# One load of 513 columns in place of two shifted loads, and the order of the last vector work of the first phase

## What was changed

The two loads of 512 columns become one load of 513 columns into a wider `b_X` (pitch 514); the token is columns 1 to 512 and its predecessor columns 0 to 511. The difference goes into a buffer of its own, `b_D`, in the place of `b_XS`. In the last stage of the first phase, convolution half 1 and `fk` move ahead of `diff(0)`, and the four transposes of `fk` on PE (with their copies on ACT) run after groups 21, 22, 23 and 23 instead of 20 to 23.

```diff
--- before.py
+++ after.py
@@ -186,8 +186,8 @@
     a_junk, o = at("a_junk", [128, 2, C], BF16, o)
     a_xnb, r3 = at("a_xnb", [128, 4, C], BF16, o)
     o = r2
-    b_X, o = at("b_X", [128, H, 512], BF16, o)
-    b_XS, o = at("b_XS", [128, H, 512], BF16, o)
+    b_X, o = at("b_X", [128, H, 514], BF16, o)
+    b_D, o = at("b_D", [128, H, 512], BF16, o)
     b_fq, o = at("b_fq", [128, 2, H, 128], BF16, o)
     b_eq, o = at("b_eq", [128, H, 128], BF16, o)
     assert o <= r3
@@ -322,8 +322,7 @@
         else:
             e.wait_ge(SM["dv_xr"], 2 * st)
         e.wait_ge(SM["d_sxn"], 16 * (st + 1))
-        e.dma_start(out=b_X[:], in_=xn_sp[:, :, 512 * st + 2:512 * st + 514]).then_inc(SM["d_X"], 16)
-        e.dma_start(out=b_XS[:], in_=xn_sp[:, :, 512 * st + 1:512 * st + 513]).then_inc(SM["d_X"], 16)
+        e.dma_start(out=b_X[:, :, 0:513], in_=xn_sp[:, :, 512 * st + 1:512 * st + 514]).then_inc(SM["d_X"], 16)
 
     def sync_prog(e):
         def load_x(r):
@@ -524,8 +523,10 @@
                     v_tiles(st, (g - 9) // 2)
                 if st + 1 < NST and g in (16, 17, 19, 21):
                     xn_tiles(st + 1, (16, 17, 19, 21).index(g))
-                if st + 1 == NST and g >= 20:
-                    fk_tiles(st, g - 20)
+                if st + 1 == NST and g >= 21:
+                    fk_tiles(st, g - 21)
+                    if g == 23:
+                        fk_tiles(st, 3)
 
         def free_bank(n):
             if n < 3:
@@ -728,8 +729,10 @@
                     t_out(t_v(st, (g - 9) // 2), a_vt[:, (g - 9) // 2, :, 0:128])
                 if st + 1 < NST and g in (16, 17, 19, 21):
                     xn_out(st + 1, (16, 17, 19, 21).index(g))
-                if st + 1 == NST and g >= 20:
-                    fk_out(st, g - 20)
+                if st + 1 == NST and g >= 21:
+                    fk_out(st, g - 21)
+                    if g == 23:
+                        fk_out(st, 3)
                 if st + 2 < NST and g in (20, 23):
                     sums(4 * st + (8 if g == 20 else 9))
 
@@ -905,15 +908,15 @@
             e.tensor_tensor(fl, fl, top, ALU.add).then_inc(SM["dv_fk"], 1)
 
         def conv_done(st):
-            return 2 * st + 2 if st < NST - 1 else 2 * st + 1
+            return 2 * st + 2
 
         def diff(st, q):
             if not due("diff", st, q, NST):
                 return
             if q == 0:
-                e.wait_ge(SM["d_X"], 32 * (st + 1))
-            mix_n[q] = own(e.tensor_tensor(b_X[:, 2 * q:2 * q + 2, :], b_X[:, 2 * q:2 * q + 2, :], b_XS[:, 2 * q:2 * q + 2, :],
-                                           ALU.subtract))
+                e.wait_ge(SM["d_X"], 16 * (st + 1))
+            mix_n[q] = own(e.tensor_tensor(b_D[:, 2 * q:2 * q + 2, :], b_X[:, 2 * q:2 * q + 2, 1:513],
+                                           b_X[:, 2 * q:2 * q + 2, 0:512], ALU.subtract))
 
         def mix_k(st, h):
             if not due("mix_k", st, h, NST):
@@ -926,7 +929,7 @@
                     e.wait_ge(SM["pe_d"], RING[("K", st - 1, 7)] + 1)
             if h % 2 == 0:
                 after(mix_n[h // 2])
-            inst = e.tensor_scalar(b_xk[:, h, :], b_X[:, h, :], s_muk[:, h:h + 1], None, ALU.mult)
+            inst = e.tensor_scalar(b_xk[:, h, :], b_D[:, h, :], s_muk[:, h:h + 1], None, ALU.mult)
             if h % 4 == 3:
                 inst.then_inc(SM["dv_mk"], 1)
 
@@ -934,7 +937,7 @@
             if not due("sum_k", st, q, NST):
                 return
             e.wait_ge(SM["dv_mk"], 2 * st + q + 1)
-            e.tensor_tensor(b_xk[:, 4 * q:4 * q + 4, :], b_xk[:, 4 * q:4 * q + 4, :], b_XS[:, 4 * q:4 * q + 4, :],
+            e.tensor_tensor(b_xk[:, 4 * q:4 * q + 4, :], b_xk[:, 4 * q:4 * q + 4, :], b_X[:, 4 * q:4 * q + 4, 0:512],
                             ALU.add).then_inc(SM["dv_xk"], 1)
 
         def mix_r(st, h):
@@ -946,7 +949,7 @@
                     e.wait_ge(SM["d_sxn"], 16 * NST)
                 else:
                     e.wait_ge(SM["pe_d"], RING[("R", 4 * st - 1, 1)] + 1)
-            inst = e.tensor_scalar(b_xr[:, h, :], b_X[:, h, :], s_mur[:, h:h + 1], None, ALU.mult)
+            inst = e.tensor_scalar(b_xr[:, h, :], b_D[:, h, :], s_mur[:, h:h + 1], None, ALU.mult)
             if h % 4 == 3:
                 inst.then_inc(SM["dv_mr"], 1)
 
@@ -954,7 +957,7 @@
             if not due("sum_r", st, q, NST):
                 return
             e.wait_ge(SM["dv_mr"], 2 * st + q + 1)
-            e.tensor_tensor(b_xr[:, 4 * q:4 * q + 4, :], b_xr[:, 4 * q:4 * q + 4, :], b_XS[:, 4 * q:4 * q + 4, :],
+            e.tensor_tensor(b_xr[:, 4 * q:4 * q + 4, :], b_xr[:, 4 * q:4 * q + 4, :], b_X[:, 4 * q:4 * q + 4, 0:512],
                             ALU.add).then_inc(SM["dv_xr"], 1)
 
         made, added = [0], [0]
@@ -980,6 +983,9 @@
             if nxt:
                 norm(2 * st + 3)
             else:
+                e.wait_ge(SM["dv_conv"], 2 * st + 1)
+                conv(st, 1, 0, 7)
+                fk(st)
                 e.wait_ge(SM["d_c"], 48)
                 for q in range(4):
                     diff(0, q)
@@ -987,8 +993,7 @@
                     mix_k(0, h)
                 sum_k(0, 0)
                 sum_k(0, 1)
-                fk(st)
-                e.wait_ge(SM["dv_fk"], NST)
+                break
             e.wait_ge(SM["dv_conv"], 2 * st + 1)
             conv(st, 1, 0, 7)
```

## The program it belongs to

```python
xn = layernorm(x)
# attention part: softmax over 14 power-of-two offsets, a causal 7-tap convolution of v, linear attention
q, k, v = split(xn @ Wqkv)
conv    = depthwise_conv7(v)                       # causal, per channel
fk, fq  = elu(k) + 1, elu(q) + 1
low     = (fq @ (fk^T v)) / (fq . sum(fk) + 1e-6)  # fk^T v is summed over all tokens
attn    = (softmax_at_offsets(q, k, v) + conv + low) @ Wo
# channel mixing: every token is mixed with the token before it
x_prev  = shift_by_one(xn)
xr = mu_r * xn + (1 - mu_r) * x_prev               # = mu_r * (xn - x_prev) + x_prev
xk = mu_k * xn + (1 - mu_k) * x_prev
ffn = sigmoid(xr @ Wr^T) * (relu(xk @ Wk^T)**2 @ Wv^T)
y = x + xn + attn + ffn                            # as the kernel sums it
```

## The kernel as it stood

| what | value |
|---|---|
| time, median of 3 runs | 1106.58 us (1106.08 to 1110.12) |
| profiled execution: its own time / span of its slowest core (core 3) | 1110.51 us / 1109.0 us |
| spans of the eight cores | 1095.3 to 1109.0 us |
| busy: PE / DVE / ACT / POOL | 1034.9 / 809.5 / 708.6 / 85.9 us |
| DMA moved | 180.54 MB in 83868 packets |
| chain that ended last: PE / DMA / DVE | 76% / 13% / 4% |
| of it, DMA b_XS<-xn_sp | 5% |

### Profiler output for the unedited kernel

One profiled execution on the slowest core, in us unless ns is written; L12 is line 12 of the kernel. 1 busy time (PEld: TensorE's weight loads), 2 busy tenths in 40 slices (PEclk: granted clock), 3 DMA queues, 4 the chain that ended last, 5 costly groups with the idle time before them and its releaser, 6 DMA issues.

```text
span 1109.0 us, 24782 instructions; the slowest of 8 cores (1095.3 to 1109.0 us)
## 1 busy us (share of the span) xinstructions
PE 1034.9 (93%) x7696; PEld 588.7 (53%) x7696; DVE 809.5 (73%) x1777; ACT 708.6 (64%) x1140; POOL 85.9 (8%) x119
## 2 busy tenths in 40 slices
PE   2789999999999998879999999999999999999996
PEld 1345555445455554445555555556566566556653
DVE  2746786959696958668688687687787787687664
ACT  5457777677777654635756656657667667657651
POOL 2002122020212011000000000000000000000000
PEclk9899999999999999889999999999999999999998
DMA  8999999756855399953734835645745745845430
GB/s 180 177 193 201 203 167 239 123 149 119 167 147 125 101 171 203 267 154 102 166 126 146 213 119 164 184 139 179 215 143 174 219 144 173 218 131 185 144 106 39
DMA packets 83868, 180.54 MB, mean 163 GB/s; under 512 B 7840, under 2 KB 30368, under 8 KB 83744
## 3 DMA queue, kind: packets, MB, share of 16 engines
q1 hardware_dynamic: 57712, 105.49, 33.7%
q0 software_dynamic: 26032, 73.47, 31.3%
HBM read 134.84 MB, written 58.79 MB: 175 GB/s over the span
## 4 chain that ended last, share of the span: by engine, by line
PE 76%; DMA 13%; DVE 4%; issue 3%; ACT 2%; SPq 1%; POOL 0%; DVEq 0%; ACTq 0%; POOLq 0%
PE PS L636 35%; PE PS L516 23%; PE PS L580 6%; DMA b_XS<-xn_sp 5%; DMA a_wpk<-wqkv 4%; PE PS L562 3%; PE PS L557 3%; DMA b_vf<-v_sp 2%; PE PS L471 1%; PE PS L489 1%; PE PS L480 1%; PE PS L591 1%; PE PS L497 1%; PE PS L600 1%; DMA cv_sp<-a_cv 1%
## 5 line engine op out<-in xcount | busy, mean ns | idle before, releaser
L778 ACT ACTIVATE b_e<-PS,s_con 128x512 bf16<-128x512 f32 (+1 forms) x368 | 220.6, 632 | 113.8 <-PE PS L562 106.0
L516 PE MATMUL PS<-a_xf,a_wpk 128*128 128x512 bf16 x512 | 121.1, 391 | 12.9 <-DMA a_wpk<-wqkv 10.8
L636 PE MATMUL PS<-b_wo,b_hf 128*128 128x512 bf16 x512 | 124.1, 387 | 6.8 <-DVE b_r L1117 5.4
L636 PE MATMUL PS<-s_wv,b_ka 128*128 128x512 bf16 x512 | 120.7, 379 | 3.4 <-DVE b_r L1117 3.0
L636 PE MATMUL PS<-s_wr,b_xr 128*128 128x512 bf16 x512 | 121.6, 381 | 0.8 <-ACT b_r L800 0.4
L636 PE MATMUL PS<-b_xk,s_wk 128*128 128x512 bf16 x512 | 119.9, 379 | 0.2
L516 PE MATMUL PS<-a_xf,a_wpv 128*128 128x512 bf16 x512 | 117.2, 383 | 2.9 <-DMA a_wpv<-wqkv 1.5
L890 DVE TENSOR_TENSOR a_cv<-a_cv,a_tmp 128x2048 bf16<-128x2048 bf16 x96 | 117.0, 1219 | 3.1 <-DVE a_cv L890 3.1
L516 PE MATMUL PS<-a_xf,a_wpq 128*128 128x512 bf16 x512 | 117.9, 381 | 0.0
L868 DVE TENSOR_SCALAR a_tmp<-a_vh,s_cw 128x512 bf16<-128x512 bf16 x384 | 110.2, 354 | 6.1
L516 PEld LDWEIGHTS PS<-a_xf,a_wpk 128*128 128x128 bf16 x512 | 49.9, 100 | 70.4 <-issue 20.6
(11 more groups left out here) (101 smaller groups left out, 1777.8 us busy)
## 6 DMA issues: line engine op xcount, KB each, us to landing
b_x<-x SPq DMA_DIRECT2D x32, 512.0 KB, 7.3
y<-b_x POOLq DMA_DIRECT2D x32, 512.0 KB, 2.9
b_vf<-v_sp SPq DMA_DIRECT2D x40, 258.0 KB, 6.2
a_x<-x SPq DMA_DIRECT2D x20, 512.0 KB, 10.5
b_kf<-k_sp SPq DMA_DIRECT2D x40, 256.0 KB, 5.3
v_sp<-a_vt POOLq DMA_DIRECT2D x8, 1032.0 KB, 10.3
b_vn<-v_sp SPq DMA_DIRECT2D x32, 258.0 KB, 4.8
xn_sp<-a_xf POOLq DMA_DIRECT2D x8, 1024.0 KB, 19.2
```

Of the source, the lines that this page charges most:

```text
L516: last = e.matmul(bank(n % 3), wp[:, kc, 128 * m:128 * (m + 1)], a_xf[st % 2][:, kc, :], start=(kc == 0), stop=(kc == 7), skip_group_check ...
L636: last = e.matmul(bank(n % 3), lhs, rhs, start=(kc == 0), stop=(kc == 7), skip_group_check=True)
L778: e.activation(dst, src, AF.Exp, bias=s_con[:, 0:1], scale=SCL).then_inc(SM["ac_e"], 1)
```

## Measured

The edit hardly moved the run time (-0.43%).

| | before | changed |
|---|---|---|
| median | 1109.73 us (1104.36 to 1120.7, 20 runs) | 1106.62 us (1098.51 to 1275.24, 20 runs) |
| ratio, 95% interval | | 0.9957 [0.9936, 0.9978] |
| profiled execution / slowest core's span | 1110.51 / 1109.0 us (core 3) | 1110.45 / 1108.9 us (core 0) |
| DMA packets / moved | 83868 / 180.54 MB | 75548 / 172.17 MB |

The profiled executions took the same time, so the place of the change has to be read by itself.

A forecast was written before the change was run, and what follows sets the result against it. At the seam between the phases the prediction took PE to wait for DVE, and DVE for loads, with PE not the limit. Gains of 2.6 + 5.4 + 1.7 = 9.7 us gave a forecast of 1097 us, range 1090 to 1104.

The forecast's parts named there:

- 2.6 us up to the first key matmul: At the phase seam, stage 0's sums end near 438.6 us, so the first key matmul, before at 441.28, starts 2.6 us earlier.
- 5.4 us for PE's idle time: PE's 5.38 us idle, while DVE waits 6.78 us for stage 1's second load, was to go.
- 1.7 us for the slow matmuls behind it: The eight matmuls behind PE's idle time, taking 3.57 us, were to give back 1.7 us, being slow only after the wait.
- the reorder fills DVE's idle time before stage 0's differences: The second convolution half (15.5 us) was to fill DVE's 9.95 us wait for stage 0's second load after the first half.
- stage 1's load goes out some 10 us earlier: Store and stage 1's load were to leave some 10 us earlier, the load landing near 471 us, when DVE asks.
- The way to a slower kernel: Odd-column subtraction at half rate: 28 in later stages add about 17 us, about 1114 us; slower by over 0.5%: chance 0.07.
- the later stages give nothing: In the stages after the seam PE is busy nearly throughout, so no gain was counted there.

## Afterwards

### Why the prediction was wrong

The direction was right; the gain was half of the forecast (4.8 of 9.7 us, ratio 0.9957 [0.9936, 0.9978]), and the time of 1106.62 us lies above the range of 1090 to 1104. Part of that is the base: the forecast started from 1106.58 us, the median of three runs, and 20 runs of the same kernel gave 1109.73, 3.2 us more. The main cause: the moved convolution half had a wait of its own. It overwrites half of `a_cv`, and the store of what stood there was still in flight, 24.58 us on its way on the slowest core. On all eight cores DVE waited 3.7 to 5.6 us for it, and the first key matmul came 7.1 us later than before (48.8 against 41.7 us from the start of the last stage's first convolution half, called the common start below; medians of eight cores). With a buffer of its own for that half the wait was gone, the figure was 43.0, and the kernel took 0.9924 [0.9895, 0.9952] of the time before, where the changed kernel beside it took 0.995 [0.9924, 0.9976]. The forecast was a sum of three terms, 2.6 us up to the first key matmul, 5.4 us for PE's idle time and 1.7 us for the slow matmuls behind it. In the medians of eight cores the first came as a loss of 7.1 us; the other two came as gains of 5.4 and 2.4.

Point by point:

- That the reorder fills DVE's idle time before stage 0's differences, and the first key matmul starts 2.6 us earlier: failed. The step costed the moved work by its length (15.5 us forecast, 15.8 measured) and left out what it waits for. The wait stood in the source, in `conv`: its first tap waits for the store of the previous stage's same half. Before the change nobody saw it, because the half started some 42 us after the store had been issued, at 433 against 391 us, and the store took 28.5; in the new place DVE asked for the buffer 19.4 us after the store had been issued, at 417.75 against 398.36.
- The base of that step was also one core's. The idle time of 9.95 us was that of the slowest core; in the same execution the other seven had from none to 10.9, and the first key matmul came at 40.6 to 46.6 us after the common start, on three cores already at the 40.6 that the single load alone gave. Against the median of 41.7, the new order could not win even without the wait: with it gone, the matmul came at 43.0. The sum of lengths itself was good: from the start of the slowest core's half it gave 43.4.
- That stage 1's load goes out some 10 us earlier, so that DVE's wait of 6.78 us and PE's of 5.38 go, and the eight matmuls behind run at full speed: the waits went, and the matmuls took 1.89 us instead of 3.57. The reason was wrong. On the slowest core the load was issued 65.4 us after the common start in the changed kernel (467.85 less 402.44) and 63.6 before (458.84 less 395.25), and in the medians of eight cores 64.0 and 60.6: later, not earlier. The step let the store in front of the load leave with the end of the moved half; but in GpSimd's program that store stands behind the last store of `q`, and it left 14 us after the half had ended (453.19 against 438.9). The load arrived in time because it is one load instead of two: with the new order and two loads six of eight cores still waited 1.2 to 5.3 us for the second one, and the kernel was 5.8 us slower than before (1.0053 [1.0026, 1.008]). With the single load and the old order no core waited for a load of stage 0 or 1, and the kernel took 0.9913 [0.9879, 0.9947] of the time before, 9.6 us less. That this is the gain forecast for both parts together is luck: the forecast gave 2.6 us of it to the order.
- The way to a slower kernel, the subtraction at half rate because one operand starts on an odd column, did not happen. The rows of the differences, before and after (duration in ns, least, median, largest):

```profile
L915 DVE TENSOR_TENSOR b_X<-b_X,b_XS x32: 681/684/694, 420.5 to 981.0; 128x1024 bf16<-128x1024 bf16 x32
```

```profile
L918 DVE TENSOR_TENSOR b_D<-b_X x32: 683/686/689, 443.6 to 981.0; 128x1024 bf16<-128x1024 bf16 x32
```

- That the later stages give nothing: right. From the third group of output matmuls to the end it took 606.3 us before and 606.1 after, though each later stage loads half as many bytes of tokens.

So the change is the sum of a gain and a loss: the single load alone wins 9.6 us, the order alone loses 5.8, and together they won 4.8 and, measured beside the two, 5.5 us.

That the profiled executions took the same time, 1110.51 and 1110.45 us, says nothing of this: the last stage's convolution began at 395.7 to 402.4 us in the changed kernel's profile and at 391.1 to 397.1 in the other. The same changed kernel began it at 385.4 to 391.6 us when it was profiled again, so that shift is not the kernel's.

How the store came to take 24.58 us was not tried. The Trainium skill, "DMA: Bandwidth & Descriptors", section "Queues, rings and completion order", says that each DMA engine takes turns, packet by packet, between the queue rows that have work for it. The trace agrees so far that transfers of two issuing engines were slow together: the 1 MB store that GpSimd had issued just before took 24.4 us, its weight load just behind 28.9, and two loads of 256 KB that SP issued then 23.2 in the median. How much of the 24.58 us is the place in GpSimd's queue, and how much the amount in flight, stays open.

### What to carry to other kernels

Before work is moved into another engine's idle time, list everything that the moved work waits for, the store that frees its output buffer above all: a wait that was met long before at the old place shows in no row of the old profile. A store that is to go out earlier must also be looked up in the program of the engine that issues it, for what stands in front of it there. Read the idle time that is to be filled on all cores, not on the slowest alone, and ask whether another part of the same change removes it already. When a change has two parts, run each by itself: here one part held the whole gain and the other gave half of it back.

### What the runs showed of the hardware that had not been expected

- The bf16 subtraction of 128 x 1024 elements took 686 ns with one operand one column (2 bytes) off, and 684 ns with both aligned. The Trainium skill, "VectorE: DVE Perf Modes", section "Mode 2×_1P", asks for 4-byte alignment for two results per cycle; the measurement, the same time either way, differs from that, and agrees with the Trainium skill, "Vector Engine (DVE) Microarchitecture Reference", section "5.1 Performance modes", by which 4-byte alignment makes no difference.
- One load of rows of 1026 bytes landed sooner in the median than either of the pair of loads of 1024 that it replaced; since the pair was in flight together, this does not tell the price of the row length alone. To landing, in us (least, median, largest), the changed kernel's load on core 0, and then the first and the second load of the kernel before on the same core:

```profile
DMA to landing us min/median/max: 8.0/8.6/14.9
```

```profile
DMA to landing us min/median/max: 9.3/10.8/14.4
```

```profile
DMA to landing us min/median/max: 14.1/17.8/32.8
```

- The same kernel's first phase differs from execution to execution by more than the whole change is worth: the last stage's convolution started at 395.7 to 402.4 us in one profile of the changed kernel and at 385.4 to 391.6 in another. Whether both ran on the same chip is not on record.
